# Per-head keys placed by DMA instead of by mask products

**Profiler page.** One profiled execution on the slowest core, in us unless ns is written; L12 is line 12 of the kernel. 1 busy time (PEld: TensorE's weight loads), 2 busy tenths in 40 slices (PEclk: granted clock), 3 DMA queues, 4 the chain that ended last, 5 costly groups with the idle time before them and its releaser, 6 DMA issues. The chain is left out here.

```text
span 3591.9 us, 48747 instructions
## 1 busy us (share of the span) xinstructions
PE 2549.7 (71%) x14017; PEld 1975.3 (55%) x14025; DVE 1945.4 (54%) x5602; ACT 1237.4 (34%) x2869; POOL 1764.3 (49%) x1586
## 2 busy tenths in 40 slices
PE   0088999999788569943598484965053888669993
PEld 0065666666566469922376383644043666449993
DVE  8778888887447601179658316766065754301114
ACT  0134343333556335513256242431121110324551
POOL 3367575665335445523335254752666344364552
PEclk9999999999899689975699697985555765789997
DMA  9599400000000057610000150000154100117776
GB/s 142 113 124 125 54 1 9 0 10 1 7 1 17 23 171 211 186 53 2 9 2 11 62 162 27 1 4 7 51 146 117 34 13 16 38 53 228 224 225 162
DMA packets 291703, 255.12 MB, mean 71 GB/s; under 512 B 45337, under 2 KB 258239, under 8 KB 291264
## 3 DMA queue, kind: packets, MB, share of 16 engines
q1 hardware_dynamic: 263936, 210.86, 27.3%
q0 software_dynamic: 23360, 39.95, 3.4%
q10 hardware_dynamic: 4224, 2.10, 0.2%
HBM read 170.57 MB, written 90.33 MB: 73 GB/s over the span
## 5 line engine op out<-in xcount | busy, mean ns | idle before, releaser
L1292 PE MATMUL l0a_ps_a<-s_zb,l0a_w 128*128 128x512 f32 x512 | 244.3, 604 | 13.6 <-DVE l0a_mid L1161 13.3
L986 POOL TENSOR_TENSOR l0a_spec<-l0a_prods 128x1024 f32<-128x1024 f32 x64 | 166.7, 2605 | 149.9 <-DVE l0a_prods L910 149.8
L2563 POOL DMA_INDIRECT returned<-l3f_ex_yout,l3f_ex_back x158 | 155.1, 982 | 65.4 <-issue 65.0
L2494 DVE TENSOR_SCALAR l3f_ex_back<-l3f_ex_xin 128x2 int32<-128x2 f32 x79 | 13.4, 169 | 288.9 <-PE l3f_ex_ps_o L2444 250.5
L1304 PEld LDWEIGHTS l0a_ps_o<-l0a_w,l0a_mid 128*128 128x128 f32 x1024 | 132.2, 192 | 65.9 <-issue 49.4
L2477 ACT ACTIVATE l3f_ex_mid<-l3f_ex_ps_u,l3f_ex_weights 128x256 f32<-128x256 f32 x316 | 123.7, 474 | 109.6 <-PE l3f_ex_ps_u L2434 109.6
L910 DVE TENSOR_TENSOR l0a_prods<-l0a_ps_a,s_kf 128x1024 f32<-128x1024 f32 x128 | 150.6, 1218 | 18.7 <-PE l0a_ps_a L820 9.5
L2444 PEld LDWEIGHTS l3f_ex_ps_o<-l3f_ex_weights,l3f_ex_mid 128*128 128x128 f32 x1264 | 153.5, 192 | 4.0
L2444 PE MATMUL l3f_ex_ps_o<-l3f_ex_weights,l3f_ex_mid 128*128 128x128 f32 x1264 | 153.9, 275 | 0.0
L2563 POOL DMA_INDIRECT returned<-l0f_ex_yout,l0f_ex_back x128 | 125.7, 982 | 53.6 <-issue 53.1
L2434 PE MATMUL l3f_ex_ps_u<-l3f_ex_xt,l3f_ex_weights 128*128 128x256 f32 x632 | 151.9, 384 | 0.0
(11 more groups left out here) (672 smaller groups left out, 7459.2 us busy)
## 6 DMA issues: line engine op xcount, KB each, us to landing
l3f_ex_weights<-in_L_ffn_packed_dram SPq DMA_DIRECT2D x79, 514.0 KB
l0f_ex_weights<-in_L_ffn_packed_dram SPq DMA_DIRECT2D x64, 514.0 KB
slots_in<-zero SPq DMA_DIRECT2D x1, 24897.0 KB, 210.7
l1f_ex_weights<-in_L_ffn_packed_dram SPq DMA_DIRECT2D x23, 514.0 KB
l3f_ex_xin<-slots_in SPq DMA_DIRECT2D x79, 129.0 KB
slots_in<-zero SPq DMA_DIRECT2D x1, 8256.0 KB, 80.3
l0f_ex_xin<-slots_in SPq DMA_DIRECT2D x64, 129.0 KB
returned<-zero SPq DMA_DIRECT2D x1, 8192.0 KB, 103.1
```

The source lines that it names most:

```text
L986: nc.gpsimd.tensor_tensor(self.spec[:, k, :, :, :].rearrange("p m g n -> p m (g n)"), pairs[:, :, 0, :], pairs[:, :, 1, :], ALU.add).then_ ...
L1292: last = nc.tensor.matmul(self.ps_u[:, t, part, :], self.w1[:, col:col + P], self.xt[:, i % 2, :], start=True, stop=True)
L2563: nc.gpsimd.indirect_dma_start(core.returned[0:last_row + 1, :], bass.IndirectOffsetOnAxis(back[:, k, t:t + 1], 0), yout[:, k, t, :], None ...
```

**Starting point.**

| what | value |
|---|---|
| time, median of 3 | 3577.14 us (3576.47 to 3593.74) |
| profiled execution | 3593.82 us, span 3591.9 us |
| TensorE busy | 2549.7 us, 71% of the span |
| VectorE busy | 1945.4 us, 54% |
| GpSimd busy | 1764.3 us, 49% |
| ScalarE busy | 1237.4 us, 34% |
| fill of 8256 KB by one DMA, issue to landing | 80.3 us |

**Computes.**

```python
# L0_ffn, L1_ffn (then wo and an expert layer), L2_attn (also the entropy of p)
scores = einsum('bqhd,bkhd->bhqk', q, k) * scale
p = softmax(scores, axis=-1)
o = einsum('bhqk,bkhd->bqhd', p, v)
# L1_attn, spiking: spike(x) = floor(clip(x, 0, 4) + 0.5)
attn = spike(einsum('bhnd,bhmd->bhnm', q, k))
out = spike(einsum('bhnm,bhmd->bhnd', attn, v) * scale)
# L3_attn, retention
out = silu(x @ wg.T + bg) * einsum('bhij,bjhd->bihd', q_k_scores * decay, v)
```

**Change tried.**

`spread` grows from two tiles to two chunks and is cleared once per stage. For each chunk the SyncE queue issues eight DMAs, one per head, that copy the head's 16 partitions of keys (queries in the retention and the spiking attention) into their place. The products with the mask go, and so does the mask. The softmax scale, which had been folded into the mask, goes into ScalarE's copy of the keys. In the retention, the loads of the expert rows that are combined there share the SyncE queue and are issued between the placements.

```diff
-            spread = st.sb("spread", [P, 2, HEADS, P])
+            spread = st.sb("spread", [P, 2, HEADS, W])
...
+                    for c in range(NCH):
+                        if c < 2:
+                            sp.wait_ge(sem["cleared"], c + 1)
+                        else:
+                            sp.wait_ge(sem["score"], 2 * G * (c - 1))
+                        sp.wait_ge(sem["k" if softmax else "q"], c + 1)
+                        for h in range(HEADS):
+                            own = slice(HD * h, HD * h + HD)
+                            sp.dma_start(spread[own, c % 2, h, :], moving[own, c % 2, :]).then_inc(placed_by_head[c % 2], 16)
+                        if source and c + source.AHEAD < NCH:
+                            source.fetch(sp, c + source.AHEAD)
...
-                        pe.wait_ge(sem["spread"], b + 1)
+                        if g == 0 and half == 0:
+                            pe.wait_ge(placed_by_head[c % 2], 16 * HEADS * (c // 2 + 1))
...
+                    nc.gpsimd.memset(spread[:, 0, :, :], 0.0).then_inc(sem["cleared"], 1)
...
+                    nc.gpsimd.memset(spread[:, 1, :, :], 0.0).then_inc(sem["cleared"], 1)
                     for b in range(B):
...
-                        if b >= 2:
-                            pool.wait_ge(sem["score"], 2 * (b - 1))
-                        one = moving[:, c % 2, P * (b % G):P * (b % G) + P].unsqueeze(1).broadcast_to((P, HEADS, P))
-                        nc.gpsimd.tensor_tensor(spread[:, b % 2, :, :], one,
-                                                head_mask[:, :].unsqueeze(2).broadcast_to((P, HEADS, P)),
-                                                ALU.mult).then_inc(sem["spread"], 1)
...
# the spiking attention
+                    for c in range(NCH):
+                        if c >= 2:
+                            sp.wait_ge(sem["score"], 2 * G * (c - 1))
+                        else:
+                            sp.wait_ge(sem["clear_odd" if c else "clear_even"], 1)
+                        for h in range(HEADS):
+                            own = slice(HD * h, HD * h + HD)
+                            sp.dma_start(spread[own, c % 2, h, :], spikes[own, 0, W * c:W * c + W]).then_inc(placed_by_head[c % 2], 16)
...
-                        spread_half(nc.gpsimd, b, 1).then_inc(sem["sp_hi"], 1)
...
+                    nc.vector.memset(spread[:, 0, :, :], 0.0).then_inc(sem["clear_even"], 1)
...
-                    spread_low(0)
                     for n in range(NU + 4):
...
-                            if n % 2 == 0 and n // 2 + 1 < B:
-                                spread_low(n // 2 + 1)
                             clip(n)
```

More of the change, by code:

```diff
@@ L1378, in run @@
             sem = {n: st.sem(n) for n in (
-                "w_in", "x_tr", "xt", "q_mm", "q", "k_mm", "k", "v_mm", "v", "spread", "score", "score_read",
+                "w_in", "x_tr", "xt", "q_mm", "q", "k_mm", "k", "v_mm", "v", "cleared", "score", "score_read",
                 "max", "exp", "p_tr", "pt", "pv", "rz", "o", "o_tr", "ot", "out_mm", "out", "bo",
                 "g_mm", "gate", "ones", "weighted", "summed", "scaled")}
+            placed_by_head = [st.sem("placed_even"), st.sem("placed_odd")]
             w = {n: st.sb("w" + str(i), [P, P]) for i, n in enumerate(self.w_names)}
-            head_mask = st.sb("head_mask", [P, HEADS])
             cols = st.sb("cols", [P, 4])
@@ L1407, in run @@
             col = {n: cols[:, i:i + 1] for i, n in enumerate(col_names)}
-            loads = len(w) + 1 + len(col_names) + len(row_names) + (not softmax)
+            loads = len(w) + len(col_names) + len(row_names) + (not softmax)
             values = HD + 1 if softmax else HD
@@ L1434, in _ @@
                         sp.dma_start(w[n][:, :], ins[n]).then_inc(sem["w_in"], 16)
-                    sp.dma_start(head_mask[:, :], ins["head_mask"]).then_inc(sem["w_in"], 16)
                     with nc.allow_non_contiguous_dma("one value per feature"):
@@ L1445, in _ @@
                     if source:
-                        source.sync(sp)
+                        for c in range(source.AHEAD):
+                            source.fetch(sp, c)
                     sp.wait_ge(sem["w_in"], 16 * loads)
@@ L1497, in scores @@
                         b, half = n // 2, n % 2
-                        pe.wait_ge(sem["spread"], b + 1)
+                        c, g = b // G, b % G
+                        if g == 0 and half == 0:
+                            pe.wait_ge(placed_by_head[c % 2], 16 * HEADS * (c // 2 + 1))
                         if n >= 2:
@@ L1501, in scores @@
                         if half == 0:
-                            pe.wait_ge(sem["q" if softmax else "k"], b // G + 1)
-                        mm(ps_s[:, half, :], stationary[:, b // G % 2, P * (b % G):P * (b % G) + P],
-                           spread[:, b % 2, UNIT * half:UNIT * half + UNIT, :], start=True, stop=True).then_inc(sem["score"], 1)
+                            pe.wait_ge(sem["q" if softmax else "k"], c + 1)
+                        mm(ps_s[:, half, :], stationary[:, c % 2, P * g:P * g + P],
+                           spread[:, c % 2, UNIT * half:UNIT * half + UNIT, P * g:P * g + P],
+                           start=True, stop=True).then_inc(sem["score"], 1)
                     def transpose_p(n):
@@ L1644, in copy_q @@
                             else:
-                                act.wait_ge(sem["spread"], G * (c - 1))
+                                act.wait_ge(placed_by_head[c % 2], 16 * HEADS * (c // 2))
+                        scaled = direct and not is_stationary
                         if bias:
-                            nc.scalar.activation(to[:, c % 2, :], ps_m[:, bank, :], ACT.Identity,
-                                                 bias=col[bias]).then_inc(sem[what], 1)
+                            if scaled and c == 0:
+                                act.wait_ge(sem["scaled"], 1)
+                            nc.scalar.activation(to[:, c % 2, :], ps_m[:, bank, :], ACT.Identity, bias=col[bias],
+                                                 scale=self.att_scale if scaled else 1.0).then_inc(sem[what], 1)
+                        elif scaled:
+                            nc.scalar.mul(to[:, c % 2, :], ps_m[:, bank, :], self.att_scale).then_inc(sem[what], 1)
                         else:
@@ L1748, in _ @@
                     pool.wait_ge(sem["w_in"], 16 * loads)
-                    if direct:
-                        nc.gpsimd.tensor_scalar(head_mask[:, :], head_mask[:, :], self.att_scale, None, ALU.mult).then_inc(sem["scaled"], 1)
-                        pool.wait_ge(sem["scaled"], 1)
+                    if direct and self.bk:
+                        nc.gpsimd.tensor_scalar(col[self.bk], col[self.bk], self.att_scale, None, ALU.mult).then_inc(sem["scaled"], 1)
+                    nc.gpsimd.memset(spread[:, 1, :, :], 0.0).then_inc(sem["cleared"], 1)
                     for b in range(B):
@@ L1754, in _ @@
                         if b % G == 0:
-                            pool.wait_ge(sem["k" if softmax else "q"], c + 1)
                             if self.bo:
@@ L2604, in __init__, with fetch @@
         self.norm = Norm(core, st, "c")
+    def fetch(self, sp, c):
+        R = self.AHEAD
+        if c >= R:
+            sp.wait_ge(self.used, self.per * (c - R + 1))
+        for k in range(self.r.k):
+            rows = self.core.returned[(k * NCH + c) * W:(k * NCH + c) * W + W, :]
+            sp.dma_start(self.y[:, c % R, k, :, :], rows.rearrange("(g p) d -> p g d", p=P)).then_inc(self.got[c % R], 16)
     def sync(self, sp):
-        K, R = self.r.k, self.AHEAD
         for c in range(NCH):
[L2609 to L2613, removed]
+            self.fetch(sp, c)
     def gpsimd_add(self, c):
@@ L2981, in stage_l1_attn @@
             bias = s2.sb("bias", [P, 1, P])
-            head_mask, mask_bf = s2.sb("head_mask", [P, HEADS]), s2.sb("mask_bf", [P, HEADS], BF16)
             ident_bf = s2.sb("ident_bf", [P, P], BF16)
             v = s2.sb("v", [P, 2, G, P], BF16)
-            spread = s2.sb("spread", [P, 2, HEADS, P], BF16)
+            spread = s2.sb("spread", [P, 2, HEADS, W], BF16)
             att = s2.sb("att", [P, 2, UNIT, P], BF16)
@@ L2990, in stage_l1_attn @@
             ps_s, ps_o, ps_m = s2.ps("ps_s", [P, 2, 512]), s2.ps("ps_o", [P, 2, 512]), s2.ps("ps_m", [P, 2, 512])
-            sem = {n: s2.sem(n) for n in ("in", "set", "v_tr", "v", "sp_lo", "sp_hi", "score", "att", "pv", "ohalf",
+            sem = {n: s2.sem(n) for n in ("in", "set", "v_tr", "v", "clear_even", "clear_odd", "score", "att", "pv", "ohalf",
                                           "obig", "o", "o_tr", "ot", "mm", "hb", "out", "normed")}
             norm = Norm(core, s2, "n")
+            placed_by_head = [s2.sem("placed_even"), s2.sem("placed_odd")]
             NU = 2 * B
@@ L2999, in _ @@
```

(24 more changed lines are left out.)

**Estimate beforehand.** It took TensorE's waits for GpSimd's masked blocks to bound much of the attention, VectorE the spiking stage. Savings of 66, 20, 8 and 15 us, together 109, less 24 for starts, gave 85 us: 3492 us, range 3440 to 3545.

**Outcome.** Change in run time: -3.0%.

The kernel after takes 3468.95 us (median of 4, 3466.01 to 3480.69) against 3576.8 us for the kernel before beside it (3572.05 to 3593.74). The ratio is 0.9696, interval 0.9657 to 0.9736, so the change saves about 108 us.

A forecast was written before the change was run, and what follows sets the result against it.

The forecast's parts named there:

- The waits: L0, L1 and retention: TensorE waits 88.4 us for GpSimd's masked blocks; three quarters, 66 us, counted as saved.
- The clock: Retention, granted clock 0.66: denser TensorE work may raise it, up to 40 us more saved, 15 counted.
- L2: L2 attention: TensorE is busy 175.8 of 200 us and hardly waits for GpSimd; 8 us counted as saved.
- The spiking stage: Spiking attention, bound by VectorE: 32 products of 685 ns, 21.9 us, leave it; 20 us counted as saved.
- The starts: Five attention stages: first copies cost 4 us each, VectorE's spiking clear at most 5.5 us; 24 us set aside.
- The way to the other side: Attention stages: copies 5 us late in each of 40 chunks, 200 us, kernel about 3670 us; slower 0.06.

**Why the prediction was right, and where it was not.**

Forecast were 3492 us, a range of 3440 to 3545, and a faster kernel; it took 3468.95 us. The side and the range were right. The sum behind them was forecast as 85 us and measured as 108 us, and it was put together wrongly. The sizes by stage below come from one trace of each kernel, from a stage's first score product to its last; the traces of before and after lie 127 us apart, the medians 108 us. L0 and L1 stand for the attentions of these layers' expert parts.

**The main cause.** Most of the saving comes from this: TensorE's score products no longer wait for GpSimd's in-order queue, in which the products with the head mask stood. With the blocks placed by DMA, GpSimd kept busy by clears of the same length as those mask products, and nobody waiting for them, the kernel took 0.9747 of the time before; with the score products waiting for those clears, and nothing else changed, it took 0.9934. That wait is worth 67 us. In the retention of the kernel with the wait, GpSimd stood 60.0 us, up to 11.3 us at a time, at scatters of routed rows until VectorE had staged them, and VectorE stood 96.1 us for TensorE's output products.

**The waits, counted twice.** The prediction read 88.4 us of TensorE waiting for GpSimd's products and counted three quarters, 66 us. The trace notes such a wait twice, once for the weight load and once for the product: in the retention 20.3 us and 18.7 us, which make up the 39.0 us. The products alone waited 10.9, 11.4 and 18.7 us in L0, L1 and the retention, 41.0 us in all. By its own rule the term should have been 31 us and not 66. Another 5.8 us in L0 and 5.5 us in L1 of idle time before the score products have no releaser in the trace of before; it is gone after, and comes back, as 12.2 and 11.8 us, when the score products wait for clears, so it was most likely the same wait, though no run shows that. Other waits did come next, as forecast: the score products' waits for ScalarE's exponentials went from 8.1 to 13.7 us in L0 and from 8.3 to 14.3 us in L1. Yet L0 became 16.2 us shorter, L1 16.9 us and the retention 82.6 us, each more than its own waits.

**The clock, sized too small.** The prediction saw up to 40 us in a higher granted clock in the retention and counted 15. TensorE did the same products there in 157.15 instead of 219.33 us, 62 us less, at a mean granted clock of 0.93 instead of 0.67, a mix of its two levels of 1.2 and 2.4 GHz. This was the largest term in size. How much of it belongs to the trace's own execution is seen with the mask products put back in the retention alone: the stage took 236.8 us there and 243.9 us before. In the trace of before the clock was 1.00 in the stage's first 30 us, fell to 0.86 in the 30 us in which TensorE first stood still for 3.7 us, and was 0.50 to 0.67 from then on. That the clock follows from how TensorE is fed was tried in both directions. With clears on GpSimd in the place of the mask products, and then nothing but a wait for them added, it fell from 0.81 to 0.69, and of the 48.4 us that the retention grew by, 30.8 us were longer products. With the mask products back in the retention and extra TensorE products put in front of their waits, it rose from 0.71 to 0.85. That alone gained nothing: the stage stayed at 237.9 us (236.8 without the extra products), since these took 41.0 us and the waits for the blocks stayed.

**VectorE beside GpSimd, missed.** The prediction had nothing on VectorE's operations taking longer while GpSimd runs the mask products. With the mask products kept on GpSimd but read by nobody, the kernel took 0.9868 of the time before, and with clears of the same length that read nothing, 0.9747: 1.2%, or 43 us, is what the products cost above the clears, and VectorE's longer operations on two SBUF tiles are the difference that the traces show. Its sum of two such tiles in the retention took 811 ns on the mean beside the unread products and 297 ns beside the clears; in the kernel before it took 482 ns. In L1 the unread products cost 11.9 us (208.3 against 196.4 after), and the clears 0.5 us (196.9). There the same shows in the kernel before: this operation on two SBUF tiles took 742 ns before (first line) and 345 ns after (second line; busy us, mean ns, idle before).

```profile
L646 DVE SCALAR_TENSOR_TENSOR l1f_t_t<-x,l1f_att_nmv,l1f_att_norm_rows 128x128 f32<-128x128 f32 x24 | 16.4, 742 | 0.0
...
L646 DVE SCALAR_TENSOR_TENSOR l1f_t_t<-x,l1f_att_nmv,l1f_att_norm_rows 128x128 f32<-128x128 f32 x24 | 6.8, 345 | 0.0
```

This cost overlaps with the main cause and does not add to it: with the wait for the clears alone, and no products, L1 takes 204.7 us and the retention 237.0 us, against 213.3 and 243.9 us before.

**GpSimd's own time.** The clears that nobody waits for cost 0.9747 - 0.9696, 0.5% or 18 us, though the two intervals overlap at their ends (0.9731 to 0.9764 and 0.9657 to 0.9736). In the traces most of it is in the retention (188.6 against 161.3 us), and 3.5 us in L2. This also holds a rest of slowed VectorE: its scaling of the stream took 640 ns beside the clears and 367 ns without them.

**The spiking stage, right.** Forecast were 20 us for the products that leave VectorE; the stage between its score products fell from 101.5 to 79.0 us, and VectorE's busy time in it from 99.89 to 67.80 us, more than the 21.9 us of its own products. GpSimd's products left this stage too, and no kernel undid either of them here, so the two are not parted.

**L2, too high.** Forecast were 8 us, and 1.0 us came. TensorE fills the stage: it was busy 165.97 us of 184.7 before and 177.00 of 183.7 after, since the granted clock was 0.90 instead of 0.98. Why the clock was lower there was not tried, and it is not steady: in three other kernels with the same L2 code the stage took 183.7, 183.4 and 180.5 us at 0.90, 0.91 and 0.97.

**The starts, too high.** 24 us were set aside for the first placements and clears; the stretches between the stages grew by 14.2 us. A start is eight issues of 0.59 us one after the other and, as seen in the spiking stage, 1.8 us from an issue to its landing, by estimate 8 x 0.59 + 1.8 = 6.5 us, in the place of a product of 1.9 us. VectorE's clear in the spiking stage, put at 5.5 us at most, took 1.8 us.

**The way to the other side.** The prediction saw a loss if the copies came late in every chunk. They did not: in each of the five stages, TensorE waited for a placement at one chunk, the first.

The sum came near by luck, because two errors met: the waits were put twice as high as they were, and what hung on them, the clock and the standing of VectorE, was put far too low or left out.

**What to carry to other kernels.**

A product on GpSimd that only arranges data costs more than its time: whoever needs it stands behind everything else in that queue (67 us of this kernel), and VectorE's operations on two SBUF tiles get longer beside it (295 to 811 ns for the sum here). Where the data only has to be put elsewhere and can be ready half a chunk early, DMAs on a queue with room did it here for the price of a stage's first ones, 14.2 us in five stages. When waits are added up, add those of one instruction stream, and ask of TensorE what the stops do to its clock in that stage.

**What was not expected of the hardware.**

- VectorE's operation on two SBUF tiles did not just slow down beside a GpSimd product but ended with it, twice within 0.15 us. It shows as a longer operation (0.29 to 1.61 us), not as a wait.
- GpSimd's clear, which reads nothing, left that sum alone (297 ns) but lengthened the scaling of one SBUF tile (367 to 640 ns); in the case shown, four of them ended 0.15 us after the clear.
- With the mask products back in it, the retention's clock rose from 0.71 to 0.85 by 41 us of useless products, and the stage took 237.9 instead of 236.8 us.
- SyncE spends 0.59 us on the issue of each placement of 16 partitions, so eight take 4.7 us, more than twice as long as one needs to land.
